# Moving the issue of the projections' input pieces from SyncE's queue to ScalarE's

### What is the reference?

```
xf      = fftshift(fft2(x, norm='ortho'))           # x: (8, 256, 128, 128) float32
mag     = abs(xf).mean(axis=1)                      # its 7x7 centre only feeds the next line
params  = relu(center(mag) @ w1 + b1) @ w2 + b2     # three numbers for each image
kern    = anisotropic 7x7 kernel of params          # one kernel for each image
filt    = conv7x7(real and imaginary part of xf, kern)     # zero padding
out_f   = ifftshift(einsum('bchw,oc->bohw', filt, wr))     # 256x256 channel mix, both parts
out     = ifft2(out_f, norm='ortho').real + x
```

### What does the change do?

The function that issues one piece is moved out of SyncE's program and gets the engine as an argument. For images 0 and 1 SyncE calls it as before. For images 2 to 7, ScalarE calls it in the slot in which SyncE's loop called it, behind that slot's copy of the mix and its part of `chain`, ahead of the slot's copies for the projections. SyncE's loop keeps the residual and the mix tiles. Sizes, places, waits and semaphores of a piece are the same.

```
+        def load_piece(engine, b, g, i):
+            if i == 0 and place_before(b, g):
+                front_used(engine, *place_before(b, g))
+            at, c = front_place(b, g), 32 * g + 8 * i
+            engine.dma_start(places[at][:, i, :, :], xn_d[b, :, c:c + 8, :]).then_inc(xn_in[at], 16)
+
         @block_ctx.sync
         def _(sp):
-            def load_piece(b, g, i):
...
             def load_front(b, g):
                 for i in range(4):
-                    load_piece(b, g, i)
+                    load_piece(sp, b, g, i)
...
             for t in range(TOTAL):
-                p, s = t // TILES, 2 * (t % TILES)
                 if RS <= t + 13 < TOTAL:
                     load_res(t + 13)
                 if t + XS < TOTAL:
                     load_mix(t + XS)
-                if p + 2 < NB:
-                    for at in (s, s + 1):
-                        if at in AT_LOAD:
-                            load_piece(p + 2, *AT_LOAD[at])
...
         @block_ctx.scalar
         def _(act):
...
             def slot(p, s):
                 q, f = p + 1, p + 2
                 if q < NB:
                     chain(q, s)
...
                 elif f < NB:
+                    if s in AT_LOAD:
+                        load_piece(act, f, *AT_LOAD[s])
                     if s in AT_RAW:
                         front_raw(f, AT_RAW[s])
                     if s in AT_TURN:
                         front_turned(f, AT_TURN[s])
```

More of the change, by code:

```diff
@@ L391, in _ @@
                     load_mix(t + XS)
[L392 to L395, removed]
         @block_ctx.gpsimd
```

### What does the profiler show before the change?

The page is one execution under the profiler, slowest core; times in us unless marked ns, Lnnn a source line. Parts: engine busy times, 40 slices in busy tenths (PEclk is TensorE's granted clock), DMA queues, the critical chain, the costliest instruction groups (busy, mean ns, idle before and its releaser), DMA issues.

```text
span 1771.8 us, 35892 instructions
## 1 busy us (share of the span) xinstructions
PE 1686.6 (95%) x14658; PEld 1221.3 (69%) x14658; DVE 1014.8 (57%) x2205; ACT 596.0 (34%) x1017; POOL 750.0 (42%) x516
## 2 busy tenths in 40 slices
PE   4778999999999999999999999999999999999995
PEld 1346777776776777677777777777677777777774
DVE  0044775557744677446864477545774568755552
ACT  1333333333333333333334333333333333232221
POOL 0002435444443444443443544444444444555555
PEclk8878999999999999999999999999999999999998
DMA  9982999888997889978999889989899777788863
GB/s 368 395 333 94 335 328 343 323 317 319 339 330 269 322 322 329 355 259 316 327 327 349 312 300 331 338 320 325 316 334 347 281 239 267 277 277 316 291 236 119
DMA packets 149580, 541.51 MB, mean 306 GB/s; under 512 B 17394, under 2 KB 17657, under 8 KB 149418
## 3 DMA queue, kind: packets, MB, share of 16 engines
q1 hardware_dynamic: 112554, 404.99, 65.1%
q0 software_dynamic: 36864, 134.23, 19.2%
HBM read 404.94 MB, written 134.22 MB: 304 GB/s over the span
## 4 chain that ended last, share of the span: by engine, by line
PE 86%; DMA 3%; POOL 2%; SPq 2%; DVE 2%; ACT 2%; issue 1%; DVEq 0%; POOLq 0%
PE ps L465 49%; PE ps L494 8%; PE ps L515 7%; PE ps L482 7%; PE ps L425 5%; PE ps L564 2%; POOL res L403 2%; DMA xn<-in_xn 2%; PE ps L452 1%; SPq L351 1%; PE ps L620 1%; DVE zs L968 1%; PE ps L629 1%; SPq L377 1%; PE ps L556 1%
## 5 line engine op out<-in xcount | busy, mean ns | idle before, releaser
L403 POOL TENSOR_TENSOR res<-res,zs 128x1024 f32<-128x1024 f32 x256 | 603.4, 2357 | 932.9 <-DVE zs L968 930.2
L465 PE MATMUL ps<-wrt_sb,xc 128*128 128x256 f32 x4096 | 979.9, 388 | 0.0
L465 PEld LDWEIGHTS ps<-wrt_sb,xc 128*128 128x128 f32 x4096 | 761.0, 192 | 171.3 <-issue 64.9
L981 DVE TENSOR_TENSOR res<-res,ps 128x512 f32<-128x512 f32 x512 | 317.5, 682 | 410.7 <-PE ps L515 356.2
L667 ACT ACTIVATE zs<-ps 128x512 f32<-128x512 f32 x512 | 305.5, 597 | 696.8 <-PE ps L465 692.2
L968 DVE SCALAR_TENSOR_TENSOR zs<-zs,wt,ps 128x256 f32<-128x256 f32 x1024 | 412.3, 475 | 213.7 <-PE ps L494 213.5
L406 POOL DMA_DIRECT2D out<-res x256 | 146.4, 572 | 80.8 <-POOL res L403 71.6
L494 PE MATMUL ps<-dsb,expand_sb 8*128 8x256 f32 x2048 | 147.5, 402 | 14.2 <-issue 12.7
L515 PEld LDWEIGHTS ps<-comb_sb,turned 32*128 32x128 f32 x4096 | 126.3, 186 | 45.1 <-issue 45.1
L515 PE MATMUL ps<-comb_sb,turned 32*128 32x128 f32 x4096 | 150.8, 283 | 2.7 <-DVE res L981 2.7
L667 ACT ACTIVATE dsb<-ps 128x512 f32<-128x512 f32 x144 | 86.0, 597 | 169.6 <-PE ps L482 103.3
(11 more groups left out here) (123 smaller groups left out, 672.0 us busy)
## 6 DMA issues: line engine op xcount, KB each, us to landing
xc<-in_xc SPq DMA_DIRECT2D x256, 512.0 KB, 5.3
res<-in_xm SPq DMA_DIRECT2D x256, 512.0 KB, 4.8
out<-res POOLq DMA_DIRECT2D x256, 512.0 KB, 5.2
xn<-in_xn SPq DMA_DIRECT2D x224, 512.0 KB, 7.1
res<-in_xn SPq DMA_DIRECT2D x32, 512.0 KB, 13.7
fold_sb<-in_fold SPq DMA_DIRECT2D x1, 448.0 KB
spread_m_sb<-in_spread_m SPq DMA_DIRECT2D x1, 448.0 KB
comb_sb<-in_comb SPq DMA_DIRECT2D x1, 256.0 KB
```

The costliest lines, as they stand in the source:

```text
L403: nc.gpsimd.tensor_tensor(v, v, zs[:, t % ZS, :, :], ALU.add).then_inc(r_add, 1)
L465: last = mm(ps[:, pair, C * i:C * (i + 1)], xc[:, t % XS, h, P * n:P * (n + 1)], wrt_sb[:, h, :], start=(h == 0), stop=(h == CH - 1))
L981: tt(rows, rows, ps[:, 2 + i, :].rearrange("p (n o) -> p n o", o=OG), ALU.add).then_inc(gam_add, 1)
```

### What were the times without the change?

| what | value |
| --- | --- |
| median of three runs | 1785.2 us |
| the profiled execution's own time | 1773.64 us |
| its span in the trace | 1771.8 us |
| TensorE busy on matmuls (PE) | 1686.6 us, 95% of the span |
| VectorE busy (DVE) | 1014.8 us, 57% |
| GpSimd busy (POOL) | 750.0 us, 42% |
| ScalarE busy (ACT) | 596.0 us, 34% |
| mean granted TensorE clock | 0.976 of full speed |
| loads and stores | 541.51 MB, 306 GB/s in the mean |
| SyncE's queue waiting for stores ahead of residual loads (SPq L369) | 1015.8 us in 198 waits |
| SyncE's queue waiting for mixes ahead of mix loads (SPq L360) | 290.0 us in 122 waits |

### What happened to the run time?

Run time went up by 0.57%.

The changed kernel took 1800.08 us, the median of 20 runs (1786.37 to 1808.78); the kernel before took 1791.27 us in 20 runs beside it (1778.14 to 1808.86). The ratio of the runs is 1.0057, with a 95% interval of 1.0037 to 1.0077 (the two medians alone give 1.0049): slower by about 10 us, little, but clear of the noise. The profiled execution of after took 1804.13 us. That of before took 1773.64 us, less than any of its 20 timed runs, so the spans of the two traces differ by 30.5 us, three times those 10 us. They show where the time goes; the ratio says how much it is.

The account below looks back on a forecast made before the run. The prediction took TensorE, busy for 95% of the span, to bound the kernel. Its sum, 1785 + 8 - 4, came to about 1789 us; it predicted 1788 us, with a range of 1772 to 1806 us.

Parts of the forecast that it names:

- the two terms of the sum: Plus 8 us for TensorE's longer waits for ScalarE's copies, minus 4 us for residual, mix and piece loads coming sooner.
- its waits for the loads of the start-up: TensorE at L436, projections of images 0 and 1: waits of 23.5 and 8.9 us, whose pieces SyncE still issues.
- ScalarE's issues would delay its copies: 192 issues at 433 ns, 83 us on ScalarE, mostly inside its mix waits; TensorE's waits may grow by a tenth, 8 us.
- the rival: ScalarE's issues all fall between a mix and its bank-freeing copy: TensorE pays 83 us, 1868 us; over 2% slower: chance 0.11.
- SyncE's 1015.8 us of waiting for stores: SyncE's waits for stores, 1015.8 us, were said to hold nothing that TensorE waits for.
- residual and mix loads gain: On SyncE's queue these loads stand behind one issue fewer, and pieces no longer wait behind a store: 0 to 5 us gained.

Follow-up runs that it names:

- the second pair: Profiles of the kernel before and the changed kernel, both run again unchanged on one chip: 1780.41 us and 1792.23 us, ratios 0.9994 and 1.0059 to the kernel before.

### Why the prediction held in time and missed the reason

The prediction was 1788 us (its sum came to 1789), no change that counts, with a range of 1772 to 1806 us; the kernel took 1800.08 us, 0.57% slower (interval 0.37 to 0.77%). The time is inside the range, but that is luck as far as the reasons go: of the two terms of the sum, one did not show up, and the other had the wrong sign for the load that mattered. Of the 12 us between forecast and measurement, 6 are the kernel before, which took 1791.27 us beside the changed one and not 1785.2 us; and the small net change is what a loss of 1.45% and a gain of 0.63%, neither of them forecast, left over.

**The main cause of the outcome** is where 24 of the 192 pieces stand. Of the eight groups of input pieces of an image, the last, group 7, is asked for near the image's end, in slots 49 to 53. Its four pieces for each of images 2 to 7, asked for by ScalarE, all start ahead of a residual load without slack, where SyncE had asked for the last two behind it: once for each image, a store lets SyncE ask for the last residual tile of a chunk of eight, VectorE waits for it to add to the chunk, and TensorE's `spread` waits for VectorE. At the six boundaries between images that have such pieces, TensorE's waits at the spread grew from 12.1 to 27.1 us. With these 24 alone on ScalarE the kernel took 1804.18 us, 1.0145 of the kernel before. With these 24 alone put back on SyncE it took 1769.24 us, 0.9937. With all 192 on ScalarE but these 24 cut to an eighth of their bytes it took 1757.97 us, 0.9890, and the waits at the six boundaries were 1.5 us.

**That TensorE bounds the kernel, and that its waits for the loads of the start-up stay** was right: 23.5 and 8.9 us before, 23.4 and 8.9 us after.

**That ScalarE's issues would delay its copies by an estimated 8 us** did not happen. TensorE's waits for ScalarE, in the two rows that the prediction named, are 4.5 and 2.1 us in both kernels. An issue takes 334 ns, where the sum had put in SyncE's 433 ns, and it can run beside a copy. In the timeline of after, start and duration come first:

```profile
613.50 0.38 ACT L662 ACTIVATE bmix<-ps 128x256 f32<-128x256 f32 x1 [0.27 <-PE ps L559]
613.50 0.34 ACTq L347 DMA_DIRECT2D xn<-in_xn  x1
```

So the rival, in which TensorE pays 83 us of issues in full, had no ground either.

**That SyncE's 1015.8 us of waiting for stores hold nothing TensorE waits for** is the step that failed. The sentence rests on the rows that name a load as TensorE's releaser. But TensorE waited for a load at one remove: store, residual load, VectorE's addition, spread. The row stood among TensorE's waits, 12.7 us at the spread with "issue" as its releaser, and among VectorE's waits 54.5 us for the residual load named the cause. After the change they were 30.7 and 82.0 us.

**That residual and mix loads gain because one issue fewer stands ahead of them** (0 to 5 us, since no wait named it) had the wrong sign for the load that mattered. In the median the residual loads landed in 5.1 us where it was 4.8 us, and the mix loads in 5.8 us where it was 5.3 us. The medians are not what cost the time, though: with group 7 back on SyncE they were 5.2 and 5.8 us, and the kernel was faster. In SyncE's loop the residual load stood ahead of the last pieces, and that order shielded it. At one place between two images it took 7.70 us from its issue to VectorE's start before, and 9.91 us after. When SyncE asked for all pieces itself, but ahead of its residual load, the kernel took 1804.19 us, 1.0150: the loss without any issue on ScalarE. The Trainium skill, DMA: Bandwidth & Descriptors, section "Issuing engines are not separate DMA queues", says that transfers asked for by different engines run on the same 16 DMA engines and interleave, so that a further issuing engine saves only the time of the issue. The traces agree as far as they go: around that place the DMA engines were busy for a share of 0.92 before (517 to 533 us) and 0.97 after (520 to 538.5 us), so that a load had little room beside others, whoever asked for them.

**The clock** was left out of the sum. Behind waits of 5.61 and 3.49 us the granted clock of the next ten microseconds or so was 0.70 and 0.64, where it stayed at 1.00 behind a wait of 1.24 us. In the first pair of traces TensorE was busy 12.5 us longer for the same matmuls, on top of 18.0 us more of waits. The Trainium skill, TensorE: Matmul & The Clock Gate, section "What's actually happening", says that the lower level is the default and that activity releases it. The stretch behind the wait of 5.61 us agrees: the granted clock was 0.50 from 540 to 546 us, with TensorE at work, and 1.00 from 546 to 550 us. The falls some 108 us later, with TensorE busy throughout (0.57 from 648 to 652 us), don't follow from it.

**What stays open.** The other seven groups on ScalarE made the kernel faster by 0.63% (interval 0.31 to 0.94%). With group 7 back on SyncE the waits at the six boundaries were 12.9 us, between the two profiles of the kernel before (12.1 and 13.1 us), so the gain is not there, and no profile shows where it comes from. How much of the longer chain is the slower store, and how much the slower load, was not tried apart either. At the one place followed, the first pair of traces has 0.42 us more up to the load's issue and 2.21 us more behind it, the second pair 2.26 and 3.46 us.

### What carries over to other kernels?

Here, with DMA engines busy for 0.92 to 0.97 of the time around the place that counts, the order of issue within one queue was a priority, even if nobody meant it as one: with the pieces ahead of the residual loads instead of behind them the kernel took 1.5% longer. Before moving transfers to another queue, look for the load that stands ahead of them and has no slack, and keep the moved ones behind it. A wait whose releaser the profile doesn't name has to be followed through the program; here a 12.7 us row with "issue" beside it led through VectorE to a residual load and a store, and at the place followed the length of that chain gave the wait in every trace. Undoing a change for one group at a time can find two effects of opposite sign behind a small net one: here 0.9937 and 1.0145 behind 1.0057.

### What did the runs show of the hardware?

- A DMA issue on ScalarE's queue took 334 ns in the median of 192, and one is seen to start in the same instant as a copy on the engine (613.50 us). TensorE's waits for ScalarE's copies did not grow (4.5 and 2.1 us in both kernels).
- A wait of TensorE costs more than its length once the clock falls behind it: the sixteen matmuls of the spread took 2.09 us behind a wait of 5.61 us, and 1.15 us, from the timeline, at the unit ahead (521.99 us), where it had not waited.
- The clock can fall without a wait beside it: from 648 to 652 us TensorE was busy throughout, and its granted clock was 0.57.
- 24 loads of 512 KB, asked for ahead of a load that others wait for, cost the kernel 1.45% from a second queue; with all 192 ahead of such loads on the loads' own queue it cost 1.50%.
